# A gather of 128 rows cut to the 125 rows that are used

**Profile.** One profiled execution on the slowest core, in us unless ns is written; L12 is line 12 of the kernel. 1 busy time (PEld: TensorE's weight loads), 2 busy tenths in 40 slices (PEclk: granted clock), 3 DMA queues, 4 the chain that ended last, 5 costly groups with the idle time before them and its releaser, 6 DMA issues. The chain is left out here.

```text
span 3090.0 us, 45612 instructions
## 1 busy us (share of the span) xinstructions
PE 2262.1 (73%) x12080; PEld 1583.3 (51%) x12080; DVE 2095.1 (68%) x8099; ACT 1514.5 (49%) x3235; POOL 1836.5 (59%) x1780
## 2 busy tenths in 40 slices
PE   0785989899557666667667765766666787789997
PEld 0453666566445445545555554554554555554443
DVE  0524655555489888777888886988875788347775
ACT  0342646556345445444455543555553666056664
POOL 0003757767677777776777776777771333037775
PEclk9786989899678788877888887888888899589998
DMA  2001424333333333333333333333332000000000
GB/s 64 8 10 49 114 78 114 112 90 112 93 104 103 103 106 103 101 104 87 106 105 104 104 101 94 103 104 104 103 105 80 5 5 4 2 1 0 0 0 20
DMA packets 88478, 224.27 MB, mean 73 GB/s; under 512 B 30113, under 2 KB 35388, under 8 KB 87990
## 3 DMA queue, kind: packets, MB, share of 16 engines
q0 software_dynamic: 73728, 201.42, 22.8%
q1 hardware_dynamic: 14517, 20.12, 2.3%
HBM read 210.49 MB, written 1.53 MB: 69 GB/s over the span
## 5 line engine op out<-in xcount | busy, mean ns | idle before, releaser
L1604 POOL DMA_INDIRECT arena<-in_tables,idx x1536 | 1519.5, 989 | 810.7 <-issue 446.9
L396 PE MATMUL psum<-QKb,q_slot 128*125 128x512 f32 x384 | 258.1, 759 | 360.3 <-PEq L394 360.2
L424 PE MATMUL psum<-att,v_b 125*17 125x125 f32 x3392 | 480.8, 292 | 10.9 <-PEq L421 9.8
L829 ACT ACTIVATE arena<-arena,vals 125x128 f32<-125x128 f32 x1536 | 463.6, 396 | 19.7 <-ACTq L825 19.7
L1234 DVE CUSTOM_DVE_ANT_0 arena<-arena,q_cur 125x128 f32<-125x128 f32 x1536 | 338.7, 285 | 185.9 <-DMA arena<-in_tables,idx 184.6
L411 PE MATMUL psum<-ident,att 125*125 125x125 f32 x1696 | 293.1, 305 | 166.7 <-PEq L405 161.2
L411 PEld LDWEIGHTS psum<-ident,att 125*125 125x125 f32 x1696 | 249.0, 210 | 265.5 <-issue 254.2
L424 PEld LDWEIGHTS psum<-att,v_b 125*17 125x17 f32 x3392 | 324.6, 104 | 112.0 <-issue 31.4
L455 PE MATMUL psum<-arena,ident 125*125 125x128 f32 x3072 | 373.5, 282 | 4.9 <-PEq L453 4.7
L455 PEld LDWEIGHTS psum<-arena,ident 125*125 125x125 f32 x3072 | 364.7, 197 | 13.3 <-issue 9.9
L1622 POOL TENSOR_TENSOR att<-att 128x500 f32<-128x500 f32 x192 | 238.3, 1245 | 200.8 <-POOLq L1621 200.6
(11 more groups left out here) (192 smaller groups left out, 3456.6 us busy)
## 6 DMA issues: line engine op xcount, KB each, us to landing
arena<-in_tables,idx POOLq DMA_INDIRECT x1536
arena<-in_W SPq DMA_DIRECT2D x2, 2048.0 KB, 10.3
q_slot<-QKb SPq DMA_DIRECT2D x64, 46.9 KB
o_cm<-o_half SPq DMA_DIRECT2D x128, 23.4 KB
q_slot<-q_slot SPq DMA_DIRECT2D x64, 46.9 KB
sums<-o_half SPq DMA_DIRECT2D x128, 1.5 KB
arena<-in_x SPq DMA_DIRECT2D x5, 268.1 KB
out<-h_tok SPq DMA_DIRECT2D x4, 312.5 KB
```

Of the source, the lines that this page charges most:

```text
L396: pe.matmul(bank[first][0:ROWS, :], lhsT, KTb[:, 0:512], start=True, stop=True)
L424: ins = pe.matmul(bank[BANK_O][0:VW, ROWS * (i % 3):ROWS * (i % 3 + 1)], v_b[:, h, c, :], pt[n % 2][:, ROWS * c:ROWS * (c + 1)], start=(c ...
L829: ins = act.activation(up, up, ACT.Copy, scale=vals[:, k:k + 1])
L1604: pool.indirect_dma_start(out=G[:, c, r, :], out_offset=None, in_=t["tables"], in_offset=bass.IndirectOffsetOnAxis(ap=idx[p][:, k:k + 1], ...
```

**Starting point.**

| what | value |
|---|---|
| time, median of 3 runs | 3097.18 us (3091.66 to 3099.36) |
| time of the profiled execution | 3092.04 us |
| span of the profiled execution | 3090.0 us |
| mean granted TensorE clock | 0.842 of full speed |
| TensorE busy | 2262.1 us (73%) |
| VectorE busy | 2095.1 us (68%) |
| ScalarE busy | 1514.5 us (49%) |
| GpSimd busy | 1836.5 us (59%), 1519.5 us of it the 1536 gathers |
| moved by the gathers' DMA queue | 201.42 MB in 73728 packets |

**Computes.**

```python
s, idx = jax.lax.top_k(sub_scores, K)                      # K = 8
all_scores = (s[:, :, 0, :, None] + s[:, :, 1, None, :]).reshape(-1, H, K * K)
all_idx = (idx[:, :, 0, :, None] * E + idx[:, :, 1, None, :]).reshape(-1, H, K * K)
best_s, best_pos = jax.lax.top_k(all_scores, K)
indices = jnp.take_along_axis(all_idx, best_pos, axis=-1)
w_down = w_down_embed[indices]
w_up = w_up_embed[indices]
x = jnp.einsum('nd,nhkd->nhk', q_tok, w_down)
x = jax.nn.gelu(x)
vals = x * jax.nn.softmax(best_s, axis=-1)
out = jnp.einsum('nhk,nhkd->nd', vals, w_up)
```

**Patch.** Each gather writes 125 partitions in place of 128, with 125 row numbers in place of 128. The buffer of row numbers shrinks to 125 partitions, and the two memsets that zeroed it are gone.

```diff
-        idx = [sb(f"idx{p}", [C, PK_ROWS], U32) for p in range(2)]
+        idx = [sb(f"idx{p}", [ROWS, PK_ROWS], U32) for p in range(2)]
...
-                dve.scalar_tensor_tensor(idx[parity][0:ROWS, :], r_ij[:, 0, :], float(C), r_ij[:, 1, :],
+                dve.scalar_tensor_tensor(idx[parity][:, :], r_ij[:, 0, :], float(C), r_ij[:, 1, :],
                                          ALU.mult, ALU.add).then_inc(idx_ready, 1)
...
             for c in range(4):
                 dve.sem_inc(ring_free[c], 1)
-            for p in range(2):
-                ins = dve.memset(idx[p][:, :], 0)
-            settle(ins)
             for r in range(PIECES):
...
                             pool.indirect_dma_start(
-                                out=G[:, c, r, :], out_offset=None, in_=t["tables"],
+                                out=G[0:ROWS, c, r, :], out_offset=None, in_=t["tables"],
                                 in_offset=bass.IndirectOffsetOnAxis(ap=idx[p][:, k:k + 1], axis=0),
                             ).then_inc(gathered[c], 16)
```

**Estimate beforehand.** The prediction took GpSimd, at 1.28 us a gather over 1536 gathers, to set the pace. It charged 50 us for later landings on five rotating engines, nothing for fewer bytes or memsets off the path: 3147 us, range 3040 to 3400 us.

**Outcome.** The edit cost 11.2% of the run time.

The changed kernel takes 3445.43 us (median of 4 runs, 3441.88 to 3448.7), the kernel before 3098.27 us beside it: a ratio of 1.112, with a 95% interval of 1.1102 to 1.1139. The profiled execution took a span of 3439.8 us, 349.8 us more than before's.

The account below looks back on a forecast made before the run.

Parts of the forecast that it names:

- GpSimd sets the pace: Where the gathers are issued, GpSimd takes 1.28 us a gather; 10 ns more or less on each are 15 us.
- Five engines, 25 rows each: In each gather's DMA, 125 rows go to five engines, each moving 25 rows in place of 8.
- The price of it: Gathers on five rotating engines land 1 us later, delaying each of 68 late waits: 70 us at most, 50 taken.
- A list that is dearer to write: On GpSimd, writing an uneven list may cost more than an even one; no size given, it widens the top.
- The same five engines always, +230 us: In the gathers' DMA, the same five engines take 1.43 us against GpSimd's 1.28: 230 us slower; no chance of its own.
- A faster kernel, 23 ns less a gather and 3061 us: GpSimd's 989 ns go with the rows, 23 ns less each, 36 us in all: 3061 us; faster had chance 0.32.

**Why the prediction was wrong.**

I forecast 3147 us, 50 us more than before, in a range of 3040 to 3400 us; the changed kernel took 3445.43.

**What made it slower.** A gather of 125 rows keeps GpSimd busy 1214 ns at the median where one of 128 rows took 946. Over 1536 gathers its busy time grows by 389 us (1519.5 to 1908.6), 44 us of idle time between them is used up, and the stretch from first to last gather is 345 us longer, in a kernel that takes 3445.43 us for 3098.27. The cause is how rows are dealt to the 16 DMA engines. The packets show 16 x 8 rows for 128 and 5 x 25 for 125, with fillers for the eleven other engines, so that every engine's list has 25 entries in place of 8. GpSimd's time on a gather follows the length of that list, counted in started groups of four:

| rows | engines with data x rows each | groups of four an engine | median ns of a gather |
|---|---|---|---|
| 25 | 5 x 5 | 2 | 946 |
| 128 | 16 x 8 | 2 | 946 |
| 126 | 14 x 9 | 3 | 997 |
| 125 | 5 x 25 | 7 | 1214 |
| 127 | 1 x 127 | 32 | 2548 |

The two rows with five engines give 268 / 5 = 53.6 ns for each further group above 839 ns. That gives 946 for 128 rows (946 measured), 1000 for 126 rows (997) and 2554 for 127 (2548). So the 268 ns between 128 and 125 rows are five more groups, and nothing is left for the uneven deal as such. A straight line in rows (13.4 ns each above 879) fits less well: 986 for 128 rows and 2581 for 127. The groups of four were read from these medians afterwards, and no run was made to test them. Packets of 4,096 bytes hold four rows too, but packets aren't what counts: with rows of half the bytes the 25 rows of an engine went in four packets in place of seven, and a gather still took 1209 ns.

**GpSimd sets the pace: right.** I said that GpSimd sets the pace while it gathers, and that every nanosecond of a gather counts nearly 1536 times there. It does: 0.89 us of span for each microsecond of gathers (345 / 389). With 126 rows, 51 ns more at the median and 66 us of busy time made the kernel 58 us slower.

**Five engines, 25 rows each: right.** By the Trainium skill (DMA: Bandwidth & Descriptors, Why a DMA increments its semaphore by 16 and not by 1) a DMA uses the largest number of engines up to 16 that divides its rows. The packets agree for these indirect gathers, with 5, 14 and 1 engines for 125, 126 and 127 rows. The same section says that on this path all 16 engines signal the end; the 16 four-byte packets that every gather has beside its rows and fillers, in every run, fit that.

**The price of it: the step that failed.** I charged the five engines with a later landing, 1 us in each of 68 waits of GpSimd for a free chunk, and took 50 us of it for the sum. A list that is dearer to write was left as something that "widens the top", without a number, although the same text had 10 ns of a gather at 15 us. That term was nearly all of the result, about 345 us, and the landing term was about nothing: GpSimd's waits for a free chunk, which it was to lengthen, shrank from 91 us to 53, and with half the bytes in each row the packets' share of the engines fell from 23.7% to 12.3% and the kernel took 3455.86 us, 11 of them for an added memset, beside 3445.43. An engine's own load did triple as worked out (the packets of one of the five add up to 1.50 us a gather, from 0.46), but one gather loads only five of the sixteen, the gathers are issued 1.52 us apart, and the five change (next paragraph).

**The same five engines always, +230 us: not what happened.** I gave a rival in which the same five engines serve every gather and are too slow for GpSimd's pace. The packets' times rule it out. With 125 rows six or more packets with rows were under way at once for 392 us of the 2402; with 128 rows, on all sixteen engines, more than 16 were under way for 10 us. With 127 rows the one engine's packets add up to 6.27 us a gather, 9.6 ms for all, and the gathers took 5.9 ms. Nor did halving the load show in VectorE's waits, 522 us beside 520. The rival's price happened to lie nearest to the measured one, for another reason.

**A faster kernel, 23 ns less a gather and 3061 us: wrong.** This way to the other side had GpSimd's time on a gather go with its rows. It doesn't go with the rows in total: a fifth of the rows on five engines (25 rows, 5 each) took 946 ns, what 128 rows on sixteen take, and the kernel 3099.09 us.

**The range was too low at the top**, 3400 us against 3445.43. The list's cost, a term of the engine that sets the pace, stood in it without a price: 200 ns more a gather already give 3400, and no row of before spoke against more.

**What to carry to other kernels.**

Deal an indirect gather evenly to all 16 engines, even if some of what it brings is thrown away: here 128 rows, three of them useless, save 347 us, and the nearest row counts cost 1.9% (126), 11% (125) and 125% (127). Other multiples of 16 weren't run. Price such a gather by what its issuing engine spends on writing the list, and by the rows that one DMA engine gets, not by rows or bytes in total. Where the engine that issues is the pacemaker, a change of the instruction it issues has a term of its own in the sum, and if no row prices it, the range has to cover a good part of its present duration.

**What the runs showed of the hardware.**

- Engines without data aren't skipped: they get fillers, as many entries as the others have rows. So a gather of 127 rows took 528 packets, and one of 128 rows took 48.
- Bytes cost GpSimd nothing. A gather of 512-byte rows and one of 1,024-byte rows took GpSimd 1209 and 1214 ns. This agrees with the Trainium skill (Perfetto Trace Analysis, DMA Instruction — SWDGE (GPSIMD)): the time that is shown for such an instruction ends when the last descriptor is written, and not when the data has moved.
- The list's length wasn't free. The Trainium skill (DMA: Bandwidth & Descriptors, Anatomy of one DMA — SWDGE (gpsimd) path) calls descriptor generation "small, variable"; here each further group of four entries an engine took about 53 ns, which made 1214 ns of 946 for 125 rows, and the measurement decides.
- With all 127 rows on one engine, GpSimd stood still after the seventh and the fourteenth gather of each chunk of 16, for 8.2 us at the median and about 1520 us in all beyond the usual 0.30 us. Each time it went on 1.0 to 1.3 us after the last packet of all gathers issued so far had ended. What sets off this wait isn't known.
- The engines change from gather to gather: with 127 rows, on one engine each time, packets of two or more gathers were under way at once for 3.8 ms of the 5.9 ms.
